# A graph, mixer and attention tower: shorter prologue, zero matmuls, shifted pieces, tile-by-tile last products

**Profile.** One profiled execution on the slowest core, in us unless ns is written; L12 is line 12 of the kernel. 1 busy time (PEld: TensorE's weight loads), 2 busy tenths in 40 slices (PEclk: granted clock), 3 DMA queues, 4 the chain that ended last, 5 costly groups with the idle time before them and its releaser, 6 DMA issues.

```text
span 850.3 us, 17245 instructions
## 1 busy us (share of the span) xinstructions
PE 824.0 (97%) x6592; PEld 777.0 (91%) x6592; DVE 654.6 (77%) x1125; ACT 567.8 (67%) x941; POOL 477.1 (56%) x721
## 2 busy tenths in 40 slices
PE   4999999999999999999999999999999999999997
PEld 3999999999999999999998999889999998899897
DVE  5678777778879778688789778768876878876566
ACT  2667676776677766776786767667766676645643
POOL 2355555657856566556755657446566754464233
PEclk8999999999999999999999999999999999999999
DMA  4201001101101001001010010000100100000000
GB/s 140 106 13 22 16 7 22 19 4 23 23 3 23 18 7 24 12 13 21 4 24 17 8 23 12 14 17 7 24 12 13 23 2 14 1 5 4 8 4 10
DMA packets 25294, 16.21 MB, mean 19 GB/s; under 512 B 22290, under 2 KB 23940, under 8 KB 24970
## 3 DMA queue, kind: packets, MB, share of 16 engines
q1 hardware_dynamic: 25226, 15.29, 7.4%
HBM read 11.91 MB, written 3.38 MB: 18 GB/s over the span
## 4 chain that ended last, share of the span: by engine, by line
PE 87%; DVE 7%; ACT 3%; issue 1%; DMA 1%; SPq 0%; DVEq 0%
PE ps L492 41%; PE ps L478 9%; PE ps L501 7%; PE ps L503 7%; PE ps L502 7%; PE ps L863 3%; PE ps L848 2%; PE ps L849 1%; PE ps L467 1%; PE ps L679 1%; DVE buf L1653 1%; PE ps L640 1%; DVE buf_r L1342 1%; PE ps L618 1%; PE ps L626 1%
## 5 line engine op out<-in xcount | busy, mean ns | idle before, releaser
L1112 POOL TENSOR_TENSOR buf<-buf,mean_a 128x300 f32<-128x300 f32 x510 | 382.7, 779 | 281.9 <-ACT buf L908 277.2
L492 PE MATMUL ps<-gcn_sb,buf 113*128 113x150 f32 x2736 | 391.0, 295 | 3.9 <-DVE buf_r L1342 2.9
L492 PEld LDWEIGHTS ps<-gcn_sb,buf 113*128 113x128 f32 x2736 | 361.1, 190 | 5.0 <-DVE buf_r L1342 3.8
L898 ACT ACTIVATE buf_r<-ps 128x450 fp32r<-128x450 f32 x342 | 185.9, 548 | 111.3 <-PE ps L492 111.1
L1342 DVE TENSOR_TENSOR buf_r<-ps,buf_r 128x450 fp32r<-128x450 f32 x342 | 209.4, 623 | 53.8 <-ACT buf_r L898 52.5
L908 ACT ACTIVATE buf<-ps,c,bn_t 128x900 f32<-128x900 f32 x171 | 188.4, 1102 | 86.9 <-PE ps L503 86.5
L1347 DVE TENSOR_SCALAR buf<-ps 113x512 f32<-113x512 f32 x171 | 117.8, 689 | 91.7 <-PE ps L478 90.2
L1367 DVE TENSOR_REDUCE buf<-buf 128x12 f32<-128x900 f32 (+1 forms) x171 | 184.7, 1080 | 1.2 <-POOL buf L1112 1.0
L501 PE MATMUL ps<-buf_r,w1g_h 128*128 128x450 f32 x342 | 142.7, 417 | 0.0
L503 PE MATMUL ps<-buf_r,w1g_l 128*128 128x450 f32 x342 | 125.4, 367 | 0.0
L502 PE MATMUL ps<-buf_r,w1g_h 128*128 128x450 f32 x342 | 125.1, 366 | 0.0
(11 more groups left out here) (178 smaller groups left out, 622.3 us busy)
## 6 DMA issues: line engine op xcount, KB each, us to landing
gx_rows<-gx_parts SPq DMA_DIRECT2D x22, 126.6 KB, 3.6
buf_g<-gx_rows SPq DMA_DIRECT2D x43, 63.3 KB
moe_sb<-moe SPq DMA_DIRECT2D x1, 2064.0 KB, 12.3
x_tile<-x SPq DMA_DIRECT2D x22, 84.4 KB, 3.4
buf_g<-gx_rows SPq DMA_DIRECT2D x43, 42.2 KB
tail_sb<-tail SPq DMA_DIRECT2D x1, 1269.5 KB, 7.8
buf_g<-gx_rows SPq DMA_DIRECT2D x43, 21.1 KB
gcn_sb<-gcn SPq DMA_DIRECT2D x1, 586.0 KB, 3.8
```

What stands on the lines that cost most here:

```text
L492: mm = pe.matmul(g_ps[:, v, at:at + 2 * V], h1[:, par, b, :], g("mix", BR)[:, b % 2 * 2 * V:(b % 2 + 1) * 2 * V], start=(k == 0), stop=(k ...
L898: act.activation(gh[:, par, v * HALF:(v + 1) * HALF], g_ps[:, v, :], ACT.Copy).then_inc(g_high, 1)
L1112: a = pool.tensor_tensor(split(h2w[:, par, :], SF)[:, cols, :], split(h2[:, par, :], SF)[:, cols, :], mean_a[:].rearrange("p (a v) -> p a ...
```

**Timings so far.**

| what | measured |
|---|---|
| median of three executions | 853.7 us |
| profiled execution, and its span | 852.2 us, 850.3 us |
| busy in the span: PE, DVE, ACT, POOL | 824.0, 654.6, 567.8, 477.1 us |
| PE busy and granted clock, 10 to 15 us | 1.59 us, 1.00 |
| PE busy and granted clock, 15 to 20 us | 2.57 us, 0.63 |
| PE busy and granted clock, 20 to 25 us | 4.42 us, 0.69 |
| PE busy, 100 to 360 us | 259.51 us |
| PE busy, 830 to 851 us | 14.84 us |
| last write of layer 0's weights (L1320), start | 13.62 us |

**Computes.**

```python
# x: 32 sequences x 64 times x 75 vertices x 3 channels
def layer(x, A, W, b, g, be, m, v, relu):            # three layers, 3 -> 128 -> 128 -> 64 channels
    x = einsum('uv,btvo->btuo', A, einsum('btvc,co->btvo', x, W)) + b
    x = (x - m) * (g * rsqrt(v + 1e-5)) + be
    return relu(x) if relu else x
h = layer2(layer1(layer0(x))).mean(axis=2)           # 2048 tokens of 64
# mixer: projection, convolution over 3 times, silu, running sum, gate, projection; then an MLP of 256 with gelu
h = h + mixer_and_mlp(layernorm(h))
# attention: rmsnorm, q (4 heads of 16), k and v (2 heads), rope, causal softmax, projection
u = layernorm(h); u = u + attention(rmsnorm(u, ln1_w)) @ wo.T
flat = rmsnorm(u, ln2_w)                             # 8 experts of 170, the two likeliest weighted
out = h + u + sum_e weights[:, e] * ((silu(flat @ w1[e].T) * (flat @ w3[e].T)) @ w2[e].T)
```

**Modification.** In the prologue, matmuls of zeros (22, 50, 64 and 12) stand between TensorE's waits, in place of four f32 matmuls. ScalarE's queue loads the first x, and the small constants come in three transfers. The first x sums are split straight from PSUM; their store goes in two halves, and each half's rows are loaded after their own store, one of the first three loads from ScalarE's queue. Layer 0's folded weights take fewer operations, with one on GpSimd, and the last layer's weights are made after the first relu. Queries and keys multiply all 128 rows with weights padded by zeros in place of 64 rows. In the second group, pieces from `mixer_out` to `scale_1` and from `fold` to `scores_0` move one step later, two of the router two steps; the x sums wait for the second group's last write of the steps before only. The last four blocks of `down` run for tile 30 first, then for tile 31, whose stores have a queue each.

```diff
-WARM_START = 4
+WARM = (22, 50, 64, 12)
...
-    running_sums=61, gate_y=62, mixer_out=65, add_mixer=66, square_1=67, rsqrt_1=67, add_x=68, normalise_1=69,
-    turn_1=70, scale_1=71, fc1_a=73, gelu_a=74, fc1_b=75, gelu_b=76, fc2=77, add_mlp=78, square_2=79,
+    running_sums=61, gate_y=62, mixer_out=66, add_mixer=67, square_1=68, rsqrt_1=68, add_x=69, normalise_1=70,
+    turn_1=71, scale_1=72, fc1_a=73, gelu_a=74, fc1_b=75, gelu_b=76, fc2=77, add_mlp=78, square_2=79,
     rsqrt_2=79, x_rsqrt_2=80, normalise_2=81, x_norm_2=81, turn_2=82, scale_2=83, qk_0=83, rotate_0=84, qk_1=85,
-    rotate_1=86, fold=87, keys_a=88, keys_b=88, make_values=89, copy_values=90, scores_0=90, mask_0=94,
+    rotate_1=86, fold=88, keys_a=89, keys_b=89, make_values=90, copy_values=91, scores_0=91, mask_0=94,
     scores_1=97, shift_0=95, mask_1=98, exp_0=98, probs_0=99, shift_1=99, copy_p0=100, exp_1=100, probs_1=101,
     copy_p1=102, values=105, divide=106, turn_y=107, copy_y=109, project=109, add_attention=110, rsqrt_3=110,
     residual=111, scale_twice=115, turn_tokens=116, tokens_high=117, tokens_low=117, router=118, logits=119,
-    router_exp=120, first=120, second=122, gates=123)
+    router_exp=120, first=120, second=124, gates=125)
...
-GCN_PARTS = [("at", V), ("w0", C1), ("bn0", 5 * C1), ("bn1", 5), ("bn2", 5 * C), ("bias_row", 1), ("part", 3),
-             ("a", V), ("mean_v", P), ("mix", 2 * 2 * V), ("w1", C1), ("w2", C), ("ident", P)]
-FIRST = "a"
+GCN_PARTS = [("at", V), ("w0", C1), ("w0_less", C1), ("w0_more", C1), ("bn0", 2 * C1), ("part", 2),
+             ("bn1", 5), ("bn2", 5 * C), ("a", V), ("mean_v", P), ("mix", 2 * 2 * V), ("w1", C1), ("w2", C), ("ident", P)]
...
+        def load_rows(engine, part, half):
+
+            n, row = 3 - part, (0, 3, 5)[part] * CIN
+            engine.dma_start(gxr[row:row + n * CIN, half, :],
+                             gx_rows[part:part + 1, :, half * GF // 2:(half + 1) * GF // 2, :]
+                             .rearrange("p c f v -> p c (f v)").to_broadcast([n, CIN, GF // 2 * V])
+                             ).then_inc(rows_loaded[half], 16)
+
         @block.sync
         def _(sp):
-            first = GCN_AT[FIRST][0]
-            sp.dma_start(gcn_sb[:, 0:first], gcn[:, 0:first]).then_inc(gcn_loaded, 16)
-            sp.dma_start(x_tile[:], x[0:V, :]).then_inc(x_loaded, 16)
-            sp.dma_start(gcn_sb[:, first:], gcn[:, first:]).then_inc(gcn_rest_loaded, 16)
+            first, rest = GCN_AT[FIRST][0], GCN_AT[REST_FROM][0]
+            sp.dma_start(gcn_sb[0:V, 0:first], gcn[0:V, 0:first]).then_inc(at_loaded, 16)
+            sp.dma_start(gcn_sb[0:XR, first:rest], gcn[0:XR, first:rest]).then_inc(gcn_loaded, 16)
+            sp.dma_start(gcn_sb[:, rest:], gcn[:, rest:]).then_inc(gcn_rest_loaded, 16)
             for j in range(GTILES):
                 sp.wait_ge(gx_part2, j + 1)
                 if j:
                     for half in range(2):
                         sp.wait_ge(rows_loaded[half], LOADS * j)
-                sp.dma_start(gx_rows.rearrange("p c f v -> f (p c) v"),
-                             gx_parts[:].rearrange("f p c v -> f (p c) v")).then_inc(rows_stored, 16)
-                if j == 0:
+                if j:
+                    sp.dma_start(gx_rows.rearrange("p c f v -> f (p c) v"),
+                                 gx_parts[:].rearrange("f p c v -> f (p c) v")).then_inc(rows_stored, 16)
+                else:
+                    for half, stored_half in enumerate((first_stored, rows_stored)):
+                        frames = slice(half * GF // 2, (half + 1) * GF // 2)
+                        sp.dma_start(gx_rows[:, :, frames, :].rearrange("p c f v -> f (p c) v"),
+                                     gx_parts[frames].rearrange("f p c v -> f (p c) v")).then_inc(stored_half, 16)
                     sp.wait_ge(ones_ready, 1)
                 if j + 1 < GTILES:
                     sp.wait_ge(gx_summed, j + 1)
                     sp.dma_start(x_tile[:], x[(j + 1) * V:(j + 2) * V, :]).then_inc(x_loaded, 16)
-                sp.wait_ge(rows_stored, 16 * (j + 1))
+                if j:
+                    sp.wait_ge(rows_stored, 16 * (j + 1))
                 for half in range(2):
                     if (2 * j + half) * STEPS // 2 >= NSTEP:
                         continue
+                    if j == 0:
+                        sp.wait_ge((first_stored, rows_stored)[half], 16)
                     if j:
                         sp.wait_ge(h1_summed, 2 * (STEPS * (j - 1) + STEPS // 2 * (half + 1)))
-                    row = 0
                     for part in range(3):
-                        n = 3 - part
-                        sp.dma_start(gxr[row:row + n * CIN, half, :],
-                                     gx_rows[part:part + 1, :, half * GF // 2:(half + 1) * GF // 2, :]
-                                     .rearrange("p c f v -> p c (f v)").to_broadcast([n, CIN, GF // 2 * V])
-                                     ).then_inc(rows_loaded[half], 16)
-                        row += n * CIN
+                        if (j, half, part) == (0, 0, 1):
+                            continue
+                        load_rows(sp, part, half)
                 if j == 0:
                     sp.dma_start(tail_sb[:], tail).then_inc(tail_loaded, 16)
                     sp.dma_start(moe_sb[:], moe).then_inc(moe_loaded, 16)
...
                              y_tok[:, tiles, :]).then_inc(stored, 16)
-            for tile, ready, n in ((TILES - 1, last_ready, 1), (TILES - 2, out_ready, CHUNKS)):
-                sp.wait_ge(ready, n)
-                sp.dma_start(out.rearrange("(j p) c -> p j c", p=P)[:, tile, :], y_tok[:, tile, :]).then_inc(stored, 16)
+            sp.wait_ge(last_ready, 1)
+            sp.dma_start(out.rearrange("(j p) c -> p j c", p=P)[:, TILES - 1, :],
+                         y_tok[:, TILES - 1, :]).then_inc(stored, 16)
             sp.wait_ge(stored, 16 * (CHUNKS + 1))
         @block.tensor
...
-            pe.wait_ge(gcn_loaded, 16)
+            def keep_running(n):
+
+                for _ in range(n):
+                    pe.matmul(ps[:, 6, 0:C1], idle[:], idle[:], start=True, stop=True)
+
+            pe.wait_ge(idle_ready, 1)
+            keep_running(WARM[0])
+            pe.wait_ge(at_loaded, 16)
             gx_sums(0)
+            keep_running(WARM[1])
             pe.wait_ge(gcn_rest_loaded, 16)
             pe.matmul(ps[:, 0, 0:V], g("mean_v", V), g("a", V), start=True, stop=True).then_inc(mean_summed, 1)
-            for _ in range(WARM_START):
-
-                pe.matmul(ps[:, 6, :], g("w0"), g("bn0")[:, 0:512], start=True, stop=True)
             pe.wait_ge(w0_ready, 1)
+            pe.wait_ge(first_stored, 16)
+            keep_running(WARM[2])
             pe.wait_ge(mean_ready, 1)
             pe.wait_ge(rows_loaded[0], LOADS)
             layer0(0)
+            keep_running(WARM[3])
             pe.wait_ge(h1_ready[0], 1)
...
                     if s % STEPS == 0 and not (steps and s + STEPS > steps):
-                        if steps and last_write(1, s):
-                            bank_read(1, last_write(1, s))
+                        if steps and last_write(1, s - 1):
+                            bank_read(1, last_write(1, s - 1))
                         gx_sums(i + s // STEPS + 1)
                     if steps:
...
                 bank = (bank_of(g), other_bank(g))[par]
-                rows = slice(par * C, (par + 1) * C)
                 for n, name in enumerate(("wq", "wk")):
-                    mm = pe.matmul(ps[:, bank, n * GC:(n + 1) * GC], w(name, par * C, par * C + C),
-                                   n_ch[rows, g % LANES, :], start=True, stop=True)
+                    mm = pe.matmul(ps[:, bank, n * GC:(n + 1) * GC], w(name)[:, par * P:(par + 1) * P],
+                                   n_ch[:, g % LANES, :], start=True, stop=True)
                 mm.then_inc(qk_summed[g % LANES], 1)
...
-            def down(k):
+            def down(k, tiles=range(CHUNK)):
                 c, b = divmod(k, NHB)
                 rows, e, ne = block_of_hidden(b)
                 pe.wait_ge(hh_ready, k + 1)
                 if k == 0:
                     pe.wait_ge(h2_ready, NSTEP + 1)
-                for t in range(CHUNK):
+                for t in tiles:
                     n = CHUNK * c + t
                     if b == 0 and c:
@@ -876,10 +897,14 @@
                 if UPS // 2 <= j < MOE_BLOCKS:
                     up(j)
                 while done < MOE_BLOCKS and done + down_lag(done) <= j:
-                    down(done)
+                    if done < MOE_BLOCKS - LAG:
+                        down(done)
                     for grp in range(NG):
                         pieces(grp, REST + done)
                     done += 1
+            for t in range(CHUNK):
+                for block in range(MOE_BLOCKS - LAG, MOE_BLOCKS):
+                    down(block, (t,))
         @block.scalar
...
```

(121 more changed lines are left out.)

**Predicted.** The prediction took TensorE to bound the kernel, busy 824.0 of 850.3 us. Start 5.9, middle 1.4 and end 1.0 came off 853.7 to give 845.4 us, range 842.8 to 848.8.

**After the run.** The edit saved 1.1% of the run time.

| | before | after |
|---|---|---|
| median, us | 853.6 (852.01 to 853.96) | 844.12 (843.92 to 844.46) |
| profiled execution, and its span, us | 852.2, 850.3 | 844.2, 842.4 |
| ratio to before | | 0.9893, interval 0.9876 to 0.991 |

A forecast was written before the change was run, and what follows sets the result against it.

The forecast's parts named there:

- Layer 0 starts at about 13.7, 2.8 us earlier: Start: own queue 0.4, faster first x matmuls 0.6, dropped copy 0.4, store halves 0.8, dropped load issue 0.6; from 16.55.
- x's own queue: Start: putting x on a queue of its own was to bring it about 0.4 us earlier.
- Dropping a copy: Start: one copy less was to bring layer 0 forward by 0.4 us.
- The first store: Start: storing half of the rows ahead was to take 0.8 us off 3.57 us.
- one issue less: Start: dropping one load issue was to bring layer 0 forward by 0.6 us.
- Layer 0's folded weights: Start: VectorE's weight chain was to shrink by six or so operations of 0.3 us, staying just ahead of the rows.
- The full clock gives back 0.6 + 2.2 + 0.3 us: Start: if zero matmuls keep full clock, first layer 0 and first mix give back 0.6 + 2.2, the next block 0.3.
- The rival, zeros that run at half clock and hold layer 0 up: Start: 64 zeros take 8.7 us, layer 0 starts near 18.9; total 853.7, or 855.5 us with contention; no separate chance given.
- The start's gain counts in full at the end: Start to end: the start's whole 5.9 us was subtracted from the kernel's 853.7 us, with no loss on the way.
- Wide queries and keys are worth nothing: Middle: wide queries and keys cost the same columns, so they were to gain nothing.
- The second group's places: 1.7 + 0.7 - 1.0: Middle: keys' 1.7 us and mixer output's 0.7 us waits go, about 1.0 comes back at the fold; net 1.4.
- The end is worth 1.0: End: one weighing overlaps products, 0.65 us, and half of a 0.83 us store issue leaves the path; together 1.0.

**Why the prediction was right in its total, and wrong in parts of its way.**

The forecast was 845.4 us, 842.8 to 848.8; the time is 844.12, and faster by 9.5 us where 8.3 was forecast. That the total came so near is in part luck: in the traces, which differ by 7.9 us, the start brought 2.0 us less than forecast, and the second group's places and the wide queries and keys 1.6 more. The main cause of the outcome is the prologue: with the new prologue alone the kernel before leads by 5.44 us when the loop is entered and by 3.9 at the end, and takes 848.27 us where the kernel before took 852.29 on the same chip. Its two halves are shown apart: the rows land so that layer 0 starts at 13.81 us in place of 16.55, and zero matmuls let TensorE meet them at full clock. Without the zeros the kernel takes 846.62 us, with a first mix of 4.34 us in place of 2.29.

- **Layer 0 starts at about 13.7, 2.8 us earlier.** Right in sum (2.74), with terms whose misses cancel. The first x sums start 1.63 us earlier, where 0.4 was said for x's own queue: the graph's small tile now comes by itself, too. They run no faster (1.19 us after 1.22, where 0.6 was to be won), since the clock is still low there: the zeros on both sides of them start 107 ns apart, and 56 later. Dropping a copy shortens the way to the store by 0.2 us (0.4 said). The first store is 0.7 us shorter (0.8 said). From its end to layer 0 only 0.15 us is won, where one issue less was to give 0.6, because the load itself takes 3.66 us after 3.15. Layer 0's folded weights are ready near 9.3 us, not just ahead of the rows, as forecast, but four microseconds.
- **The full clock gives back 0.6 + 2.2 + 0.3 us.** Right in mechanism, a little too large: 2.7 us, as the lead grows from 2.74 at layer 0 to 5.41 at the second mix. The 2.2 for the first mix was mis-sized: it took 4.34 us where the next took 2.32, which leaves 2.0, and it now takes 2.29. The rival, zeros that run at half clock and hold layer 0 up, did not come: 50 and then 64 zeros take 4.15 and 3.75 us and are done before the rows.
- **The start's gain counts in full at the end.** This step failed. The prediction took a shift of the start for a shift of the end, as TensorE is busy in between. But the new prologue also made each step longer, in the loop 3.795 us after 3.7815, all of it in layer 1's six matmuls (1.341 after 1.325). With the new prologue alone 3.92 of 5.44 us are left at the last x sums. New scratch tiles had moved layer 1's weights to 32 bytes past a multiple of 64; with those weights moved back to a multiple the step takes 3.784 us and the kernel 843.18. The rest of the growth, a fifth of it in plain steps and a third over eight steps, is unexplained.
- **Wide queries and keys are worth nothing.** This step failed; it counted columns and put at nothing what the distance from the matmul ahead to the one behind shows, and the mean of one instruction hides (402 ns at 64 rows, 388 at 128). They are worth 1.3 us: with 64 rows put back alone the kernel takes 845.42. Each lone piece loses 0.3 us at its edges; only the last group, whose two halves stand side by side, ran faster at 64 rows (1.07 us after 1.59). The Trainium skill names the cost under "TensorEngine Tiling (Array Packing)", Key Properties: a change of the tiling mode drains TensorE. The trace agrees, with 0.3 us for a piece. By the same section of the Trainium skill different tiles can execute matmuls in parallel. The trace agrees: two halves side by side saved 0.5 us.
- **The second group's places: 1.7 + 0.7 - 1.0.** The keys' wait of 1.7 us went and the fold's new wait came, with 0.94, as forecast. The 0.7 was wrong: that wait of a mixer's output lies in the last group, near 760 us, and stayed. In its place two waits of mixes for VectorE, 1.07 near 464 us and 0.93 near 709, went almost wholly, which the prediction had not seen. With the old places put back alone the kernel takes 847.69 us: 1.8 us of that are waits. The other 1.7 us come from the clock, which fell to 0.50 after the wait of 1.7 us, so that one mix took 3.77 us.
- **The end is worth 1.0.** Right: from the start of the last products to the end of the span it is 6.5 us after 7.55. That was read from the traces and not tried alone. From the last x sums to the end the kernel with the new prologue alone, which ends as before, gains nothing, and the changed kernel 1.1, but the wait near 709 us and the last group's queries and keys lie there too.

In the profiled spans the parts add to 3.9 for the prologue with its loss in layer 1, 1.8 for the places without the clock, 1.2 for the wide form and 1.0 for the end: 7.9, as measured. The medians differ by 9.5. The fall of the clock is the likely difference: the kernel before still has the wait of 1.7 us, and three of its first four executions took 853.49 to 853.96, while the profiled one, which kept the clock, took 852.2. The later executions of the kernel before bear this out. Of 15 on one chip seven took 851.96 to 852.44 at a mean granted clock of 0.994 or 0.995, and eight 853.0 to 853.71 at 0.992. That the longer ones had the lower clock is shown; that it fell behind this wait is argued, since none of them was traced.

**What to carry to other kernels.**

Cost a matmul that uses half of the rows by the distance between its neighbours, not by its own duration, and put two halves side by side where they can overlap. When a prologue or a scratch tile is changed, compare one step of the main loop to a hundredth of a microsecond: 0.013 us a step of the loop, and less behind it, ate more than a quarter of the start's gain here. A single wait of TensorE, here of 1.7 us, may cost more than its length, since the clock may fall behind it; remove the longest one first, and look at the next few matmuls too.

**What was not expected of the hardware.**

- A wait of 1.7 us in an otherwise busy TensorE was followed by a fall of the clock in two of four traced kernels that have it (0.50 for some 3 us, mixes of 3.54 and 3.77 us in place of 2.27), and not in the other two. After waits of 0.94 us it stayed at 1.00 in four.
- Zeros lift the clock: the first 22 start 107 ns apart, and the x sums behind them are still slow (1.19 us); among the next 50 the distance falls to 56 ns, it stays there for the 64 ahead of layer 0, and the first mix takes 2.29 us.
- A granted clock of 1.00 may mean that the trace holds no record there: without the zeros the mix took 4.34 us at a printed 1.00, ahead of the first record at 20.37 us, as it did before the change at a recorded 0.50.
- Moving layer 1's weights and the tiles behind them by 32 bytes changed a step by 0.005 to 0.011 us.
